# The last tile of the last FFN stage, in two parts on two engines

## The diff under test

In the last slots of the second FFN stage (no `attention`), tile 6 is rescaled right behind the gating of tile 7. Tile 7 is rounded in two parts, columns 0 to 511 by VectorE and 512 to 703 by Pool; VectorE rescales both parts in slot 8 ahead of adding tile 6's down product to x; TensorE turns the first four blocks when the left part is there, ScalarE copies them as soon as they are turned, and the down product starts with these four.

```diff
@@ -137,6 +137,25 @@
         pool.wait_ge(self.done[q.name + "_shifted"], j + 1)
         self.nc.gpsimd.tensor_tensor(q.data[:, p, :], q.data[:, p, :], q.magic[:, p, :],
                                      ALU.subtract).then_inc(self.done[q.name + "_rounded"], 1)
+
+    def round_part(self, engine, vector, j, cols, after, shifted, rounded):
+
+        q, p = self.q, j % 2
+        engine.wait_ge(self.done[q.name + "_magic"], j + 1)
+        vector.tensor_tensor(q.data[:, p, cols], q.data[:, p, cols], q.magic[:, p, cols],
+                             ALU.add).then_inc(self.done[shifted], 1)
+        engine.wait_ge(self.done[shifted], after)
+        vector.tensor_tensor(q.data[:, p, cols], q.data[:, p, cols], q.magic[:, p, cols],
+                             ALU.subtract).then_inc(self.done[rounded], 1)
+
+    def rescale_part(self, dve, j, cols, after, rounded, made):
+
+        q, p = self.q, j % 2
+        n = slice(cols.start // FP4_BLOCK, cols.stop // FP4_BLOCK)
+        dve.wait_ge(self.done[rounded], after)
+        dve.wait_ge(self.done[q.name + "_turned"], j - 1)
+        self.nc.vector.tensor_tensor(blocks(q.out[:, p, cols]), blocks(q.data[:, p, cols]),
+                                     spread(q.scale[:, p, n], n.stop - n.start), ALU.mult).then_inc(self.done[made], 1)
 
     def rescale(self, dve, j):
 
@@ -261,6 +280,12 @@
         H = Quantiser(nc, done, Quantised(name="h", made="h", n=HB, data=h, scale=hscale, inv=hinv, magic=hmagic,
                                           out=hq))
 
+        LEFT, RIGHT = slice(0, 4 * P), slice(4 * P, INNER)
+
+        def in_parts(j):
+
+            return not attention and j == tiles - 1
+
         def ahead(j):
 
             return front.READY <= j < tiles
@@ -363,6 +388,12 @@
                     dve.wait_ge(attention["cleared"], 1)
                 if there(t):
                     gated(t, p)
+                if in_parts(t):
+                    H.rescale(dve, t - 1)
+                if in_parts(t - 1):
+                    H.round_part(dve, nc.vector, t - 1, LEFT, 1, "h_shifted_left", "h_rounded_left")
+                    H.rescale_part(dve, t - 1, LEFT, 1, "h_rounded_left", "hq_left")
+                    H.rescale_part(dve, t - 1, RIGHT, tiles, "h_rounded", "hq")
                 if ahead(t + 3):
                     front.normalise(dve, t + 3)
                 for n in range(STAGES):
@@ -381,7 +412,7 @@
                     if proj and n == 5 and there(t - PARTS_LAG):
                         project_rest(t - PARTS_LAG)
                     if n == 4:
-                        if there(t - 1):
+                        if there(t - 1) and not in_parts(t) and not in_parts(t - 1):
                             H.rescale(dve, t - 1)
                         if ahead(t + 2):
                             X.rescale(dve, t + 2)
@@ -465,7 +496,9 @@
                     project_rope_sum(t - ROPE_LAG)
                 if ahead(t + 4):
                     front.deviation(pool, t + 4)
-                if there(t):
+                if in_parts(t):
+                    H.round_part(pool, nc.gpsimd, t, RIGHT, tiles, "h_shifted", "h_rounded")
+                elif there(t):
                     H.round_all(pool, t)
                 if ahead(t + 3):
                     X.round_all(pool, t + 3)
@@ -546,7 +579,14 @@
                 project_rows_out(t, 0)
                 if proj and there(t - PARTS_LAG):
                     project_first_part(t - PARTS_LAG)
-                if there(t - 1):
+                if in_parts(t - 1):
+                    act.wait_ge(done["h_turned_left"], 1)
+                    act.wait_ge(done["down"], t - 2)
+                    A(hqT[:, 1 - p, 0:4, :], hT_ps[:, 0:4, :], ACT.Copy).then_inc(done["hqT_left"], 1)
+                    act.wait_ge(done["h_turned"], t)
+                    A(hqT[:, 1 - p, 4, :], hT_ps[:, 4, :], ACT.Copy)
+                    A(hqT[0:tail, 1 - p, 5, :], hT_ps[0:tail, 5, :], ACT.Copy).then_inc(done["hqT"], 1)
+                elif there(t - 1):
                     act.wait_ge(done["h_turned"], t)
                     if t - 1 >= 2:
                         act.wait_ge(done["down"], t - 2)
@@ -664,10 +704,16 @@
                     project(up_ps, wuT, 1 - p, 0)
                 project_turn_rows(t, 0)
                 if there(t - 1):
-                    pe.wait_ge(done["hq"], t)
+                    if in_parts(t - 1):
+                        pe.wait_ge(done["hq_left"], 1)
+                    else:
+                        pe.wait_ge(done["hq"], t)
                     if t - 1 >= 1:
                         pe.wait_ge(done["hqT"], t - 1)
                     for k in range(HK):
+                        if in_parts(t - 1) and k == 4:
+                            last.then_inc(done["h_turned_left"], 1)
+                            pe.wait_ge(done["hq"], t)
                         rows = tail if k == HK - 1 else P
                         last = nc.tensor.transpose(hT_ps[0:rows, k, :],
                                                    hq[:, 1 - p, k * P:k * P + rows], ident[:, :])
@@ -691,11 +737,16 @@
                 if proj and there(t - MATMUL_LAG):
                     project_qk(t - MATMUL_LAG)
                 if there(t - 1):
-                    pe.wait_ge(done["hqT"], t)
+                    if in_parts(t - 1):
+                        pe.wait_ge(done["hqT_left"], 1)
+                    else:
+                        pe.wait_ge(done["hqT"], t)
                     pe.wait_ge(done["xqT"], min(t + 3, tiles))
                     if t - 1 >= 1:
                         pe.wait_ge(done["x"], t - 1)
                     for k in range(HK):
+                        if in_parts(t - 1) and k == 4:
+                            pe.wait_ge(done["hqT"], t)
                         rows = tail if k == HK - 1 else P
                         last = nc.tensor.matmul(down_ps, hqT[0:rows, 1 - p, k, :],
                                                 wdT[0:rows, k, :], start=k == 0, stop=k == HK - 1)
```

## The program it belongs to

```python
def fp4_quant_dequant(x):
    xb = x.reshape(shape[:-1] + (shape[-1] // 16, 16))
    scale = jnp.maximum(jnp.max(jnp.abs(xb), axis=-1, keepdims=True) / 6.0, 1e-12)
    xn = xb / scale
    idx = jnp.searchsorted(_MID, jnp.abs(xn))
    return (_GRID[idx] * jnp.sign(xn) * scale).reshape(shape)

def fp4_linear(x, w):
    return jnp.einsum('bsk,nk->bsn', fp4_quant_dequant(x), fp4_quant_dequant(w))

def _L0_ffn_ref(x, w_gate, w_up, w_down):        # 256 -> 704 -> 256
    h = jax.nn.silu(fp4_linear(x, w_gate)) * fp4_linear(x, w_up)
    return fp4_linear(h, w_down)

x = x + _L0_attn_a_ref(_layernorm(x), ...)
x = x + _L0_ffn_ref(_layernorm(x), ...)
x = x + _L0_attn_b_ref(_layernorm(x), ...)
x = x + _L0_ffn_ref(_layernorm(x), ...)
```

## The kernel as it stood

| | |
|---|---|
| time, median of 3 runs | 591.24 us (590.78 to 591.89) |
| the profiled execution | 596.97 us |
| its span, slowest core (core 1) | 595.2 us, mean granted clock 0.887 |
| its core 4 | 584.8 us, mean granted clock 0.915 |
| busy on core 1: PE, DVE, ACT, POOL | 84%, 69%, 43%, 44% |
| PE by the page's last five slices of 40, tenths | 7 9 9 7 6 |
| PE clock in these slices, tenths | 8 8 8 7 5 |

### One profiled run, no edit

The page is one execution under the profiler, slowest core; times in us unless marked ns, Lnnn a source line. Parts: engine busy times, 40 slices in busy tenths (PEclk is TensorE's granted clock), DMA queues, the critical chain, the costliest instruction groups (busy, mean ns, idle before and its releaser), DMA issues.

```text
span 595.2 us, 8985 instructions; the slowest of 8 cores (584.8 to 595.2 us)
## 1 busy us (share of the span) xinstructions
PE 497.9 (84%) x2994; PEld 325.3 (55%) x2994; DVE 411.7 (69%) x988; ACT 258.0 (43%) x591; POOL 262.7 (44%) x397
## 2 busy tenths in 40 slices
PE   4678778898868388997898699999999877799976
PEld 3567677787645155664565344444443244566654
DVE  1889798787594499867367778986777415886641
ACT  3643655553342021236667255566567752112110
POOL 3588988787542457747632000000100203755340
PEclk9777788987886799999899789999999998888875
DMA  7910000000003000000000000000000000000000
GB/s 212 268 29 2 0 2 1 3 1 0 1 2 70 1 0 2 0 1 1 0 2 1 1 2 3 1 2 2 1 3 0 2 1 0 2 18 9 17 11 18
DMA packets 8126, 10.27 MB, mean 17 GB/s; under 512 B 969, under 2 KB 7634, under 8 KB 8018
## 3 DMA queue, kind: packets, MB, share of 16 engines
q1 hardware_dynamic: 8082, 9.71, 6.3%
HBM read 8.60 MB, written 1.05 MB: 16 GB/s over the span
## 4 chain that ended last, share of the span: by engine, by line
PE 61%; DVE 19%; issue 8%; POOL 6%; ACT 5%; SPq 0%; DMA 0%; ACTq 0%; DVEq 0%; POOLq 0%
PE ffn_shared_ps L700 8%; PE att_OT_ps L2232 6%; PE ffn_gate_ps L594 5%; PE ffn_up_ps L594 5%; PE att_ST L2215 5%; PE att_MX L2182 5%; DVE att_maxes L2045 4%; PE gla_z_ps L1648 4%; PE ffn_hT_ps L672 2%; PE gla_score_ps L1590 2%; PE gla_bank L1682 2%; PE ffn_gate_ps L612 2%; POOL att_QT L1285 1%; PE ffn_up_ps L622 1%; PE ffn_p_misc L622 1%
## 5 line engine op out<-in xcount | busy, mean ns | idle before, releaser
L2045 DVE TENSOR_REDUCE att_maxes<-att_MX 128x1 f32<-128x512 f32 (+3 forms) x192 | 93.9, 550 | 20.6 <-PE att_MX L2185 14.0
L2160 ACT ACTIVATE att_PT<-att_ST 128x512 f32<-128x512 f32 (+3 forms) x192 | 83.2, 492 | 38.2 <-PE att_ST L2218 27.0
L2182 PE MATMUL att_MX<-att_KT,att_QT 128*128 128x512 bf16 (+3 forms) x192 | 61.8, 344 | 5.4 <-DVE att_maxes L2045 3.4
L2215 PE MATMUL att_ST<-att_QT,att_KT 128*128 128x512 bf16 (+3 forms) x192 | 60.6, 328 | 2.8 <-ACT att_PT L2160 2.3
L2122 POOL TENSOR_TENSOR x_all<-x_all,att_w_bo 128x256 f32<-128x256 f32 x8 | 5.8, 725 | 121.3 <-DVE x_all L2080 121.1
L700 PE MATMUL ffn_shared_ps<-wdT,ffn_hqT 128*128 128x256 f32 x192 | 57.4, 448 | 1.9 <-ACT ffn_hqT L554 1.9
L594 PE MATMUL ffn_gate_ps<-wgT,ffn_xqT 128*128 128x352 f32 x128 | 50.2, 543 | 8.9 <-SPq L55 7.8
L700 PEld LDWEIGHTS ffn_shared_ps<-wdT,ffn_hqT 128*128 128x128 f32 x192 | 40.2, 221 | 18.6 <-issue 8.8
L545 ACT ACTIVATE ffn_silu<-ffn_gate_ps 128x704 f32<-128x704 f32 x16 | 12.1, 757 | 87.4 <-PE ffn_gate_ps L594 87.4
L135 POOL TENSOR_TENSOR ffn_h<-ffn_h,ffn_hmagic 128x704 f32<-128x704 f32 x16 | 26.8, 1674 | 48.9 <-DVE ffn_hmagic L128 48.9
L594 PE MATMUL ffn_up_ps<-wuT,ffn_xqT 128*128 128x352 f32 x128 | 47.6, 498 | 0.0
(11 more groups left out here) (244 smaller groups left out, 1241.2 us busy)
## 6 DMA issues: line engine op xcount, KB each, us to landing
att_KT<-const_fills SPq DMA_DIRECT2D x1, 1024.0 KB, 10.7
att_QT<-const_fills SPq DMA_DIRECT2D x1, 1024.0 KB, 8.1
out<-x_all SPq DMA_DIRECT2D x8, 128.0 KB, 1.7
x_all<-x SPq DMA_DIRECT2D x1, 768.0 KB, 11.3
att_QT<-L_ffn_w_down SPq DMA_DIRECT2D x1, 704.0 KB, 12.4
att_QT<-L_ffn_w_gate SPq DMA_DIRECT2D x1, 640.0 KB, 7.4
att_QT<-L_ffn_w_up SPq DMA_DIRECT2D x1, 640.0 KB, 8.5
gla_mask<-const_level_masks SPq DMA_DIRECT2D x1, 448.0 KB, 13.0
```

The source lines that it names most:

```text
L2045: VE.tensor_reduce(maxes[:, ph, hh, i % HALF_TILES, half:half + 1], MX[:, u % UNIT_RING, 0:unit_keys(i, half)[0]], AX.X, ALU.max).then_inc ...
L2160: A(PT[:, m % 2, hh, cs:QHALF], ST[:, (GROUP * m + hh) % SCORE_RING, cs:QHALF], ACT.Exp, scale=SCALE_B).then_inc(done["exp"], 1)
L2182: last = mm(MX[:, u % UNIT_RING, 0:keys], QT[:, PHASES[ph][0], h, at:at + P], KT[:, h, k_first:k_first + keys], start=True, stop=not masked)
L2215: last = mm(ST[:, n % SCORE_RING, cs:QHALF], KT[:, h, kt * P:(kt + 1) * P], QT[:, qh, h, cs:QHALF], start=True, stop=not diag)
```

## Forecast, written ahead of the run

The prediction took the hand-to-hand chain of the last FFN's last two tiles to bound the kernel; 5.5 us gained on core 4, taken as 4.8 for the slowest core, gave 586.4 us, range 584.9 to 588.3.

## Measured

Change in run time: -1.1%.

The kernel became faster: against the kernel before it stands at a ratio of 0.9892, 95% interval 0.9866 to 0.9919, which is 584.8 us from 591.2; the three executions behind it took 583.62, 585.25 and 585.79 us. A second comparison later gave a ratio of 0.9908, interval 0.9876 to 0.9939, from 583.38 us after (median of four) and 588.38 to 590.46 us before. The ratios leave out executions in which some cores were held at a lower clock, of the kernel after 593.82 and 633.10 us in the first comparison (with which its plain median is 589.81 us), of the kernel before 609.14 and 613.97 us in the second. The first says 6.4 us, the second about 5.4.

What follows compares the result with a forecast made beforehand.

Steps and rivals of the forecast that it cites:

- Tile 6 is turned about 2.1 us earlier: Last FFN's end: rescaled right behind tile 7's gating, tile 6 is turned from 567.45 instead of 569.51 us, 2.1 us earlier.
- The last tile's product starts about 5.5 us earlier if tile 6's product stays at the full clock: Tile 7: left part turned and copied by 573.7 us, last product ending at 576.8 instead of 582.23, 5.5 us gained.
- One sum ahead of this: Tile 6 on TensorE: turning starts at 567.45, the down product at 569.05, ending at 571.9 us at full clock.
- The slowest core counts, so I take 4.8 off: Whole kernel: from core 4's 5.5 us gain, 4.8 us was taken off the time because the slowest core sets it.
- The possibility that the low clock would stay on tile 6's product: Tile 6's product ends at 573.75 us and the gain is about 4.2; 2.5 with the last product slow too.
- The way in which it could have been slower: Last two tiles: late Pool stalls VectorE, both slow each other several times over, both products at low clock: 592.7 us, chance 0.02.

Runs made afterwards that it cites:

- the second trace: The kernel before, unedited, traced once more because only four of its cores were undisturbed the first time; its slowest core's span was 587.9 us.

## Afterwards

### Why the direction was right and the size too small

**The main cause.** In the last two tiles the work of one tile waits for another engine at every step. The change shortens TensorE's waits, so the order alone ends the kernel 3.0 us earlier, and TensorE's clock, which fell during or right behind these waits, mostly no longer falls, which gives about as much again. Measured from the start of the last tile's gating to the last addition, as the mean of eight cores: 19.7 us before; 16.4 with TensorE merely kept busy in its waits by matmuls that nobody reads; 13.8 after the change, 13.4 on the six cores whose last product ran at the full clock. So 3.3 us of the old 19.7 were the low clock (19.7 less 16.4), 3.0 were the order (16.4 less 13.4), and 0.4 is lost again on average by two cores whose last product is still slow. That makes 5.9 us; the kernel's time fell by 6.4 us in the first comparison (ratio 0.9892) and by about 5.4 in the second (0.9908).

**Tile 6 is turned about 2.1 us earlier, since its rescaling moves ahead: right.** The turning began 4.84 us after the gating before and 2.65 after, 2.2 earlier, without a wait behind tile 5's product, and tile 6's product then took 3.05 us on all eight cores.

**The last tile's product starts about 5.5 us earlier if tile 6's product stays at the full clock: nearly right in its steps.** On core 4 it began at 579.18 us before and was forecast at 573.7; counted from the gating that is 14.5 and 9.0, and it began at 9.9. Of the 0.9 us missed, some 0.6 lie in VectorE's passes over the left 512 columns: forecast at 0.65 us each, they took 0.69, 0.96 and 0.96 us beside Pool's two passes. With Pool left out they took 0.69 each. So the split of the rounding between the engines costs more than it brings: with VectorE doing all of it the end comes 0.44 us earlier after the gating, at 12.95 instead of 13.39. The Trainium skill, page "SBUF — State Buffer", section "SBUF: two separate sides", says that VectorE and GpSimd hold a shared pair of ports as an exclusive lock for a whole instruction, and that a VectorE operation with two SBUF inputs takes part in this against a GpSimd one that reads SBUF. By that rule the passes would block one another in turn, and the trace agrees for Pool: its 704 columns took 1.67 us alone, so 192 would take 0.46 (an estimate by columns), and its two passes, 1.09 and 0.92 us long, each end 0.45 us behind the end of the VectorE pass that they overlapped. VectorE's first pass, begun 0.05 us ahead of Pool's, kept its 0.69; its second and third are 0.27 us longer, less than a whole pass of Pool. The remaining 0.3 us is that turning and copying the left part took 1.34 us, not 1.1. One sum ahead of this is also off: turning at 567.45, 0.88 us of it and 0.95 until the copy is there put tile 6's product at 569.28 us and its end at 572.26, where the forecast has 569.05 and 571.9. It cost nothing here, as the left part came later still.

**"The slowest core counts, so I take 4.8 off": this step failed, and the answer, 586.4 us with 584.9 as its low end, came out too slow by about 1.6 us for the first comparison's 584.8.** The term that was mis-sized is the end of the kernel before on the slowest core. The forecast took all its rows from core 4, where only tile 6's product was slow and the end came 18.0 us after the gating, and took less off for the slowest core (4.8) than for core 4 (5.5). The traces show the opposite. On the other kind of core both products were slow and the end came after 20.7 us; in the trace that the forecast was made from these were cores 3 and 5 of the four at the higher clock, with spans of 586.5 us against core 4's 584.8, and in the second trace five cores of eight, the slowest, at 587.9 us, among them. From there the change takes off 20.7 less 13.4, 7.3 us, or 5.6 where its last product is slow (20.7 less 15.1); from core 4's 18.0 it is 4.6 or 2.9. The possibility that the low clock would stay on tile 6's product was also weighed too high: it happened on no core of either trace after the change. How much of the 1.6 us this explains is less sure: the first ratio's interval reaches from 583.3 to 586.4 us, and the second ratio would give 585.8 from 591.2, within the forecast's range.

**The way in which it could have been slower, Pool late with tile 6 so that VectorE stalls, and both products slow: it did not come about.** Pool ended tile 6 just as the gating ended (565.82 and 565.83 us on core 4), so VectorE went on without a wait. The two engines did slow each other, but VectorE lost 0.54 us in all and not several times its passes. Whether Pool comes late on a core whose clock is low in these slots no run shows: in both traces after the change all eight cores turned tile 6 at 2.65 or 2.66 us.

**Which part brought it.** With the rescaling of tile 6 moved ahead alone, the mean from gating to end was 17.4 us and the kernel's time within noise of before (ratio 0.9982, interval 0.9906 to 1.0057): tile 6's product kept the full clock, but TensorE then waited 2.7 us for the last tile and the last product was slow on all eight cores. With the last tile's two parts alone it was 17.1 (ratio 0.9945, interval 0.9879 to 1.0012): tile 6's product was slow on all eight cores and the last one on none. Alone they save 2.2 and 2.6 us of the 5.9 that they save together. Each alone leaves one of the longer waits, 2.12 us ahead of turning tile 6 or 2.7 ahead of turning the last tile, and a slow product behind it; only both together close both. What wait exactly sends the clock down stays open: after the change the cores have the same waits within hundredths of a us (0.95, 1.0 and 0.47), and the last product took 3.05 us on six and 4.74 on two.

### What to carry to other kernels

At the end of a pipeline, where engines hand single tiles to one another, count each wait of TensorE twice: as time, and as the risk that the next product runs at half the clock; filling the waits with matmuls whose result is thrown away shows in one run how much of a tail is clock. Look at the same rows on several cores and forecast from the kind with the longest tail, as the slowest core sets the time. And before a chain of elementwise passes is split between VectorE and Pool, compare with leaving it whole on VectorE: here Pool's 192 columns cost the 512 beside them 0.54 us.

### What the runs showed of the hardware

- The granted clock of a core can fall to half between two bursts of work and then cover a whole product. On core 4 of the first trace of the kernel before, TensorE was busy without a break until tile 5's product ended at 567.40 us. It was then busy for 0.49 us of the stretch from 568 to 570, at a granted clock of 1.00, and for 1.05 us of the stretch from 570 to 572, at 0.83; from 572 to 574 the clock stood at 0.50, and the same twelve matmuls took 4.70 us instead of 2.98 to 3.05. These are the two levels, 2.4 and 1.2 GHz, of the Trainium skill's page "TensorE: Matmul & The Clock Gate", Part 1, section "What's actually happening", by which the gate follows how busy TensorE has recently been. The kernel with TensorE kept busy in its waits agrees: the clock stood at 1.00 until the last product ended, and both products took 3.05 us on all eight cores.
- Two cores with the same instructions and the same waits can differ through the clock alone: by 1.7 us after the change (13.4 and 15.1 us to the end) and by 2.7 before it (18.0 and 20.7).
- VectorE's passes over two float32 inputs in SBUF took 0.69 us for 512 columns and 0.35 for 192, and 0.96 for 512 with Pool at work beside it. Pool's took 1.67 us for 704 columns alone, and 1.09 and 0.92 for 192 beside VectorE.
